# Two attention layers of a graph network: sets of 32 destinations instead of runs of 625 edges

**Trace summary.** How to read it: one execution, slowest core, us unless ns; L and a number is a source line. 1 busy time by engine, 2 the same in 40 slices (tenths; PEclk the granted TensorE clock), 3 DMA queues, 4 the chain that set the end, 5 groups by cost and what they waited for, 6 DMA issues and landing times. The chain is left out here.

```text
span 7682.6 us, 134719 instructions
## 1 busy us (share of the span) xinstructions
PE 5710.9 (74%) x34478; PEld 3951.1 (51%) x34478; DVE 4692.6 (61%) x9150; ACT 2129.5 (28%) x7963; POOL 4302.8 (56%) x3493
## 2 busy tenths in 40 slices
PE   1999599999999699999996877455555555555553
PEld 0887377777777455555555666233333333333332
DVE  2998366666666466666666831466556666666564
ACT  0444222222222244444441211222112222122121
POOL 1454244444444165555552410388888888888885
PEclk9999699999999755555556887577677777777776
DMA  2433333333333222121112355344343443344333
GB/s 58 148 142 150 81 85 84 83 84 85 85 85 84 34 38 37 37 37 36 37 35 76 117 234 210 97 65 65 63 64 65 65 64 63 64 64 65 62 65 49
DMA packets 553888, 606.87 MB, mean 79 GB/s; under 512 B 358102, under 2 KB 462378, under 8 KB 537709
## 3 DMA queue, kind: packets, MB, share of 16 engines
q0 software_dynamic: 214144, 221.98, 17.6%
q1 hardware_dynamic: 338491, 382.72, 15.8%
q10 hardware_dynamic: 1104, 0.36, 0.0%
HBM read 468.29 MB, written 136.84 MB: 79 GB/s over the span
## 5 line engine op out<-in xcount | busy, mean ns | idle before, releaser
L735 POOL DMA_INDIRECT gat_src_rows<-gat_rows,gat_idx x1650 | 1631.3, 989 | 1543.8 <-PE gat_ps_agg L807 964.4
L1332 POOL DMA_INDIRECT sums<-pairs_out,pairs_to_rows x825 | 1351.2, 1638 | 260.3 <-issue 230.8
L1488 DVE TENSOR_TENSOR pairs_prod<-pairs_ps_full,pairs_basis 125x512 f32<-125x512 f32 x825 | 566.0, 686 | 980.3 <-PE pairs_ps_full L1378 980.1
L1359 PE MATMUL pairs_ps_turn<-identb,pairs_src_rows 125*128 125x125 bf16 x1650 | 290.1, 270 | 1031.6 <-DMA pairs_src_rows<-pair_rows,pairs_idx 1031.6
L763 PE MATMUL gat_ps_e<-gat_pos,att 128*4 128x125 f32 (+1 forms) x4950 | 965.9, 310 | 73.1 <-ACT gat_pos L887 54.2
L1376 PE MATMUL pairs_ps_full<-w_stack,pairs_hid 128*125 128x512 bf16 x2475 | 971.0, 516 | 60.5 <-DVE pairs_prod L1488 60.1
L1321 POOL DMA_INDIRECT pairs_src_rows<-pair_rows,pairs_idx x825 | 838.3, 1016 | 254.3 <-issue 229.9
L1025 DVE TENSOR_TENSOR_SCAN gat_fore<-gat_reset,gat_carry,gat_logit 4x625 f32<-4x625 bf16 (+1 forms) x328 | 494.8, 1508 | 732.5 <-ACT gat_logit L875 591.1
L783 PE MATMUL gat_ps_m<-ident,gat_src_rows 125*128 125x125 f32 (+1 forms) x2475 | 749.9, 351 | 131.0 <-DVE gat_spread L955 80.6
L1409 ACT COPY pairs_hid<-pairs_ps_turn 128x250 bf16<-128x250 bf16 x825 | 305.4, 370 | 1640.8 <-PE pairs_ps_full L1378 1240.9
L1359 PEld LDWEIGHTS pairs_ps_turn<-identb,pairs_src_rows 125*128 125x128 bf16 x1650 | 206.6, 152 | 1055.5 <-issue 928.0
(11 more groups left out here) (268 smaller groups left out, 9746.3 us busy)
## 6 DMA issues: line engine op xcount, KB each, us to landing
gcn_share<-dense_ew SPq DMA_DIRECT2D x50, 1562.5 KB, 14.6
pairs_src_b<-in_src SPq DMA_DIRECT2D x165, 305.2 KB
dense_ew<-dense_full SPq DMA_DIRECT2D x25, 1562.5 KB, 5.2
dense_rel<-dense_full SPq DMA_DIRECT2D x25, 1562.5 KB, 8.7
soft_share<-dense_rel SPq DMA_DIRECT2D x25, 1562.5 KB, 6.5
gat_rel_b<-rel_row SPq DMA_DIRECT2D x330, 117.2 KB
gat_src_rows<-gat_rows,gat_idx POOLq DMA_INDIRECT x1650
pairs_rel_b<-rel_row SPq DMA_DIRECT2D x165, 117.2 KB
```

The costliest lines, as they stand in the source:

```text
L735: pool.indirect_dma_start(src_rows[:, s, j, :], None, ps_.rows, bass.IndirectOffsetOnAxis(ap=idx[:, s, j:j + 1], axis=0)).then_inc(gathere ...
L1332: pool.indirect_dma_start(core.sums[c], bass.IndirectOffsetOnAxis(ap=to_rows[:, s, j:j + 1], axis=0), out[:, c, :], None, bounds_check=NP ...
L1359: mm = pe.transpose(turn_ps[j % 2][:, h, 0:ET], src_rows[0:ET, s, j, h * P:(h + 1) * P], core.identb[0:ET, 0:ET])
L1488: v.tensor_tensor(prod[:, j % 2, :, 0:NBASIS], full[j % 2].rearrange("e (c b) -> e c b", b=NBASIS), basis[:, s, j, :].unsqueeze(1).to_broa ...
```

**Old kernel.**

| what | value |
|---|---|
| median of 3 runs | 7673.72 us (7672.11 to 7681.7) |
| the profiled execution: its time, and its span in the trace | 7684.45 us, 7682.6 us |
| TensorE (PE) busy | 5710.9 us, 74% of the span |
| VectorE (DVE) busy | 4692.6 us, 61% |
| ScalarE (ACT) busy | 2129.5 us, 28% |
| GpSimd (POOL) busy | 4302.8 us, 56% |
| mean granted clock of TensorE | 0.759 of full |

**Computes.**

```python
def gatv2_layer(x, src, dst, Wl, Wr, att, bias, heads, out_ch):
    xl = (x @ Wl).reshape(N, heads, out_ch)
    xr = (x @ Wr).reshape(N, heads, out_ch)
    m = xl[src] + xr[dst]
    e = jnp.sum(jax.nn.leaky_relu(m, NEG_SLOPE) * att, -1)
    emax = jax.ops.segment_max(e, dst, num_segments=N)
    ee = jnp.exp(e - emax[dst])
    denom = jax.ops.segment_sum(ee, dst, num_segments=N)
    alpha = ee / denom[dst]
    out = jax.ops.segment_sum(alpha[..., None] * xl[src], dst, num_segments=N)
    return out.reshape(N, heads * out_ch) + bias
...
src = jnp.concatenate([edge_index[0], loops])
dst = jnp.concatenate([edge_index[1], loops])
h = gatv2_layer(x, src, dst, Wl1, Wr1, att1, b1, heads=4, out_ch=64)
h = jax.nn.gelu(h, approximate=False)
out = gatv2_layer(h, src, dst, Wl2, Wr2, att2, b2, heads=1, out_ch=64)
```

**Change tried.** The edges are grouped by destination: 98 sets of 32 nodes, each with a fixed 1,152 edge slots (9 tiles of 128, in 3 groups of 3 tiles); slots past a set's own edges are masked. `edge_windows` cuts the edge lists into sets once. `window_pass` replaces `edge_pass` in both layers. Its logits stand on one partition for each head and destination (128 or 32) and one column for each slot, with a large number added where the destination differs, so a set's softmax has one row minimum and one exponential and needs neither scans nor carried maxima. The logits' products so have 128 (or 32) wide weights and 384 columns; the returned weights, times their edge counts (one VectorE operation for each group, three a set), are the weights of the summing products, each 32 wide, over 65 columns, one for each tile and head. The leaky part is the larger of m and 0.2 m, made by ScalarE and VectorE. `finish_heads` turns the first layer's sums into columns for the next, and `finish_one` sends the second layer's through DRAM into the node layout. The path for wide graphs, which these inputs don't take, keeps `edge_pass`.

```diff
+GW = 32
+GTILES = 9
+GE = GTILES * P
+GWINS = -(-N // GW)
+GROUPS = 3
+GG = GTILES // GROUPS
+GC = GG * P
+PAD = GE + P
...
+def edge_windows(core):
...
+                for to, line in ((dsts, core.dst_line), (srcs, core.src_line)):
+                    pool.indirect_dma_start(to[:, :], None, line.rearrange("(e a) -> e a", a=1),
+                                            bass.IndirectOffsetOnAxis(ap=core.win_at[0:GWINS, WN + 1:WN + 2], axis=0)
+                                            ).then_inc(got, 16)
...
+                v.wait_ge(got, 32)
+                v.tensor_scalar(rel[:, :], dsts[:, 0:GE], core.win_node[0:GWINS, WN + 1:WN + 2], None, ALU.subtract
+                                ).then_inc(step, 1)
+                v.tensor_tensor(times[:, :], dsts[:, 0:GE], dsts[:, 1:GE + 1], ALU.not_equal).then_inc(step, 1)
...
+def window_pass(core, tag, H, rows, table, att, y):
...
+    JP = H * GW
+    CH = 2 if H == HEADS else 1
+    CW = P if H == HEADS else D
...
+    RINGS = 3
...
+        m_ps = [[st.bank(f"m{i}_{c}")[0:CW, 0:GC] for c in range(CH)] for i in range(2)]
+        e_ps = st.bank("e")[0:JP, 0:GC]
+        back_ps = [st.bank(f"back{i}")[:, 0:GG * JP] for i in range(2)]
+        out_bank = st.bank("out")
+        out_ps = [out_bank[0:JP, i * P:i * P + D + 2] for i in range(2)]
...
+            @block.gpsimd
+            def _(pool):
+                for w in range(GWINS):
+                    s = w % RINGS
+                    if w >= RINGS:
+                        pool.wait_ge(summed, GROUPS * (w - RINGS + 1))
+                    for t in range(GTILES):
+                        pool.indirect_dma_start(src_rows[:, s, t, :], None, rows,
+                                                bass.IndirectOffsetOnAxis(ap=core.win_src[:, w, t:t + 1], axis=0)
+                                                ).then_inc(rows_got[s], 16)
+            @block.tensor
+            def _(pe):
+                def features(w, g):
+                    s, k = w % RINGS, w * GROUPS + g
+                    if g == 0:
+                        pe.wait_ge(rows_got[s], base[s] + (w // RINGS + 1) * 16 * GTILES)
+                        pe.wait_ge(xr_in[s], (w // RINGS + 1) * 16)
+                        pe.wait_ge(spread_done, w + 1)
+                    if k >= 2:
+                        pe.wait_ge(pos_done, k - 1)
+                    for c in range(CH):
+                        for i in range(GG):
+                            t = g * GG + i
+                            to = m_ps[k % 2][c][:, i * P:(i + 1) * P]
+                            pe.matmul(to, src_rows[:, s, t, 1 + c * (CW + 1):1 + c * (CW + 1) + CW], core.ident[:, :], start=True,
+                                      stop=False, is_transpose=True)
+                            mm = pe.matmul(to, xr[:, s, c * CW:(c + 1) * CW], spread[0:96, s, t * P:(t + 1) * P],
+                                           start=False, stop=True)
+                    mm.then_inc(m_done, 1)
+                def logits(w, g):
+                    s, k = w % RINGS, w * GROUPS + g
+                    pe.wait_ge(pos_done, k + 1)
+                    if k >= 1:
+                        pe.wait_ge(copied, k)
+                    for c in range(CH):
+                        pe.matmul(e_ps, att[:, c, :, :].rearrange("p h j -> p (h j)"), pos[:, k % 2, c, :], start=(c == 0),
+                                  stop=False)
+                    pe.matmul(e_ps, core.big_wide[96:P, 0:H, :].rearrange("p h j -> p (h j)"),
+                              spread[96:P, s, g * GC:(g + 1) * GC], start=False, stop=True).then_inc(e_done, 1)
+                def turn(w, g):
+                    k = w * GROUPS + g
+                    pe.wait_ge(raised, k + 1)
+                    if k >= 2:
+                        pe.wait_ge(taken, k - 1)
+                    for i in range(GG):
+                        mm = pe.transpose(back_ps[k % 2][:, i * JP:(i + 1) * JP],
+                                          logit[:, w % 2, (g * GG + i) * P:(g * GG + i + 1) * P], core.ident[0:JP, 0:JP])
+                    mm.then_inc(turned, 1)
+                def aggregate(w, g):
+                    s, k = w % RINGS, w * GROUPS + g
+                    pe.wait_ge(taken, k + 1)
+                    if k == 0:
+                        pe.wait_ge(cleared, 1)
+                    if g == 0 and w >= 1:
+                        pe.wait_ge(out_done, w)
+                    for i in range(GG):
+                        t = g * GG + i
+                        for h in range(H):
+                            mm = pe.matmul(out_ps[w % 2][h * GW:(h + 1) * GW, h % 2:h % 2 + D + 1],
+                                           back[:, k % 2, i, h * GW:(h + 1) * GW], src_rows[:, s, t, own[h]],
+                                           start=(t == 0), stop=(t == GTILES - 1))
+                    mm.then_inc(summed, 1)
+                for w in range(GWINS + 2):
+                    real, one, two = w < GWINS, 1 <= w <= GWINS, w >= 2
+                    if real:
+                        features(w, 0)
+                    if two:
+                        aggregate(w - 2, 2)
+                    if one:
+                        logits(w - 1, 2)
+                    if real:
+                        features(w, 1)
+                        logits(w, 0)
+                    if one:
+                        turn(w - 1, 0)
+                    if real:
+                        features(w, 2)
+                    if one:
+                        turn(w - 1, 1)
+                        aggregate(w - 1, 0)
+                    if real:
+                        logits(w, 1)
+                    if one:
+                        turn(w - 1, 2)
+                        aggregate(w - 1, 1)
+            @block.scalar
+            def _(act):
+                def shrink(w, g):
+                    k = w * GROUPS + g
+                    act.wait_ge(m_done, k + 1)
+                    if k >= 2:
+                        act.wait_ge(pos_done, k - 1)
+                    for c in range(CH):
+                        last = act.activation(small[:, k % 2, c, :], m_ps[k % 2][c], ACT.Copy, scale=SLOPE)
+                    last.then_inc(shrunk, 1)
+                def copy(w, g):
+                    k = w * GROUPS + g
+                    act.wait_ge(e_done, k + 1)
+                    if g == 0 and w >= 2:
+                        act.wait_ge(turned, GROUPS * (w - 1))
+                    act.copy(logit[:, w % 2, g * GC:(g + 1) * GC], e_ps).then_inc(copied, 1)
+                def raise_(w, g):
+                    if g == 0:
+                        act.wait_ge(lowered, w + 1)
+                    to = logit[:, w % 2, g * GC:(g + 1) * GC]
+                    act.activation(to, to, ACT.Exp, bias=low[:, w % 2:w % 2 + 1], scale=-1.0).then_inc(raised, 1)
+                for w in range(GWINS + 1):
+                    real, one = w < GWINS, w >= 1
+                    if real:
+                        shrink(w, 0)
+                    if one:
+                        copy(w - 1, 2)
+                        raise_(w - 1, 0)
+                        raise_(w - 1, 1)
+                    if real:
+                        shrink(w, 1)
+                    if one:
+                        raise_(w - 1, 2)
+                    if real:
+                        copy(w, 0)
+                    if real:
+                        shrink(w, 2)
+                    if real:
+                        copy(w, 1)
+            @block.vector
+            def _(v):
+                def make_spread(w):
+                    s = w % RINGS
+                    v.wait_ge(rows_in[s], (w // RINGS + 1) * 16)
+                    if w >= RINGS:
+                        v.wait_ge(e_done, GROUPS * (w - RINGS + 1))
+                    v.tensor_scalar(spread[:, s, :], rel_b[:, s, :], core.win_row[:, 0:1], core.win_row[:, 1:2],
+                                    ALU.is_equal, ALU.subtract).then_inc(spread_done, 1)
+                def bend(w, g):
+                    k = w * GROUPS + g
+                    v.wait_ge(shrunk, k + 1)
+                    if k >= 2:
+                        v.wait_ge(e_done, k - 1)
+                    for c in range(CH):
+                        last = v.tensor_tensor(pos[:, k % 2, c, :], m_ps[k % 2][c], small[:, k % 2, c, :], ALU.max)
+                    last.then_inc(pos_done, 1)
+                def find_top(w, g):
+                    b = slice(w % 2, w % 2 + 1)
+                    v.wait_ge(copied, w * GROUPS + g + 1)
+                    v.tensor_reduce(top[:, w % 2, g:g + 1], logit[:, w % 2, g * GC:(g + 1) * GC], AX_X, ALU.min
+                                    ).then_inc(topped, 1)
+                    if g == GROUPS - 1:
+                        v.wait_ge(topped, GROUPS * (w + 1))
+                        if w >= 2:
+                            v.wait_ge(raised, GROUPS * (w - 1))
```

(229 more changed lines are left out.)

68 lines of the change are left out of this document (60 added, 8 removed).

**Effect.** About level: a run takes 0.43% more time than it did.

The changed kernel takes 7709.45 us (median of 6 runs, 7701.78 to 7720.94) beside 7677.45 us for the kernel before in the same runs: ratio 1.0043, 95% interval 1.003 to 1.0056. It is slower by 0.4%; a gain of 360 us was forecast. The profiled execution spans 7702.5 us, 19.9 us more than before.

The account below looks back on a forecast made before the run. The prediction took both attention passes as bound by TensorE; 120 us less in the first, 300 less in the second and an allowance of 60 sum to -360 us: 7315 us, 7080 to 7650 in 8 of 10 cases.

Parts of the forecast that it names:

- the first pass would gain 120 us: First attention pass: TensorE needs about 15.6 us a set, so 98 sets take 1530 us, 120 less.
- side work: Cutting the edges, folding the heads and the way through DRAM: an allowance of 60 us.
- the second pass at 11 us a set: Second attention pass: TensorE between full and half clock, 11 us a set, 1080 us, 300 less.
- The busy time of one, 0.99 us: Second attention pass: each gather takes 0.99 us, so a set's nine gathers need 9 us.
- TensorE's work at half clock: Second attention pass: TensorE's work on a set takes 13.8 us at half clock, 6.9 at full.
- turns: Attention passes: a turn takes 0.126 us at the full clock; nine take 1.1 us in a first-layer set.
- feature pairs: Attention passes: a pair takes 0.17 us at the full clock; a first-layer set has 18, 3.1 us.
- The 36 sums of a set: First attention pass: 36 sums of 65 columns at about 0.14 us each, 5.0 us a set.
- The way to the slower side that was named, half clock in the first pass: First attention pass: waits drop it to half clock, 29 us a set, kernel 8900 us; slower had chance 0.18.

**Why the prediction was wrong.**

It said that the first pass would gain 120 us and the second 300, and that side work would cost 60.

- **Main cause of the measured outcome.** The kernel became 32 us slower: the first pass gained 135 us and the second lost 149. In both passes, three buffers tie the gathers to the sums: the nine gathers of a set may start only when the last sums of the set three before are done; they start 1.25 us apart, in the sets that were followed TensorE goes on 2.1 us after the end of the ninth in the first pass and 1.6 us in the second, and only then can the next features and the next sums run. That circle takes about 16 us, and it set the pace of both passes, 15.5 and 15.6 us a set. With a fourth buffer in the rings and nothing else changed the passes fell from 1540 to 1191 and from 1543 to 1452 us, and the kernel from 7709 to 7267. So the circle cost 349 us in the first pass and 91 in the second, together more than the 394 us between the forecast and the time. With nearly all gathers left out instead, and three buffers, the passes took the same 1191 and 1452 us. There is another way to open the circle, which no run tried: TensorE's program puts the last sums of an earlier set behind the features that wait for rows. In the set that was followed, their weights were ready at 1506.07 us of the trace and they ran at 1510.32; with the sums ahead of the features the next gathers would start about 4 us earlier, by an estimate from these two times.

- **The step that failed: the second pass at 11 us a set.** The prediction took TensorE's work on a set as 6.9 us at the full clock and 13.8 at half, saw that nine gathers need 9 us, and put the pass between the two levels of the clock. A set took 15.6 us, 463 us more in the whole pass, which is more than the 394 us between the forecast and the time. Two things were wrong. The clock never left 0.50, in this pass as in the old one, so that TensorE's own work took 14.6 us a set: 3.6 of the 4.6 us that were missing. And the work and the gathers do not simply overlap: their limits were compared side by side, while three buffers put much of them in a row, which is the other 1.0. Of the 149 us lost, 91 went when the circle was opened; the remaining 58 are TensorE's own work at half clock, 14.6 us a set, 1452 us, against an old pass of 1394 us.

- **The gathers were mis-sized too.** The busy time of one, 0.99 us, was used for its cost. The starts are 1.25 us apart, since 0.30 us pass between the end of one and the start of the next; nine need 11.2 us, not 9. The timeline of the kernel before had that already: two of its gathers start at 1506.48 and 1507.73 us.

- **TensorE's work at half clock was close in sum** (13.8 forecast, 14.6 measured) **by errors that cancel.** Three turns (the transpositions that bring the weights back) take 0.45 us, so nine 1.35 and not 2.3. Nine feature pairs (a transposition of gathered rows and a one-hot product) take 5.4 us and not 3.1: with weights 64 columns wide a pair takes 0.60 us at half clock, with 128 columns 0.32 between two pairs in a row and 1.15 for three. Widening them alone took a further 185 us off the kernel with four buffers. What differs in the traces is when a load of weights starts: with its own product at 64 columns, with the product before at 128. The Trainium skill, "TensorEngine Tiling (Array Packing)", Restrictions, says that column tiling switches off the fast loading of weights. The records do not show the narrow loads as longer (0.13 us, against 0.15 and 0.23), so whether that rule is the reason stays open.

- **The first pass came out at the forecast time, 1540 us for 1530, for another reason.** The 36 sums of a set were priced at 0.14 us each, 5.0 us. Twelve, which are 24 instructions, take 0.48 us at the full clock, so 36 take about 1.4. At half clock, 24 instructions for four heads take 0.81 us, about as long as 6 instructions for one head (0.78). Sums of four heads go to four separate strips of 32 columns, and they run side by side. The Trainium skill, "TensorEngine Tiling (Array Packing)", Key Properties, says that tiles run independently; the trace agrees: four times the instructions in 0.81 us for 0.78. What was saved there the circle took back, so the match is luck: with four buffers a set takes 11.9 us, with three 15.5.

- **The way to the slower side that was named, half clock in the first pass, did not come.** The granted clock was 0.93 there; in one set that was followed TensorE stood idle for 3.1 us and began the features at 1508.56 us, and the clock was at half from about 1509.0 to 1512.4. With a fourth buffer it was 1.00. The kernel got slower by the second pass instead.

- **The side work is +12 us,** not 60: 24 for cutting the edges, 10 for the way through DRAM, and 22 less between the passes, read from the two profiled executions.

- **Open:** what holds the second pass at half clock. The waits for rows do not: with nearly all gathers left out, and TensorE busy in the records for all of 900 us, the clock was 0.50. Nor do the narrow weights of the features alone: with four buffers and 128-column weights it was 0.50 too.

**What to carry to other kernels.**

Before comparing what each engine needs for a step, follow one buffer around: who frees it, who fills it, how long the data take to land, and how much of that lies in a row with the number of buffers there is. Two engines that are both partly idle, and each wait once a step for the other, are the sign of it; one more buffer is the test, and leaving the transfers out tells how far it can go. Look too at what stands in an engine's program behind a wait without needing it. Take the cost of an instruction from the distance of two starts and at the shape and clock that the new code will have.

**What the runs showed of the hardware.**

- Products with weights of 32 columns to four separate strips of output partitions run side by side: 24 in 0.81 us where 6 to one strip take 0.78, both at half clock.
- Gathers of 128 rows issued one behind the other by GpSimd start 1.25 us apart, of which 0.94 us are busy.
- Feature pairs of a 32-bit transposition and a bf16 product, both with 128 columns moving, take 0.60 us at half clock with 64-column weights; with 128-column weights the distance between two is 0.32 us. Padding the weights to the full width took a group of three from 1.80 to 1.15 us. With 64 columns each load of weights starts with its own product, with 128 columns it starts with the product before.
- TensorE stayed at half clock through a pass of 1452 us, and the records show it busy in all of a stretch of 900 us.
